# Sixteen-head cross-attention: the negated maxima added on DVE in place of PE's row products

## The edit

The spreading products now write the negated maxima to all 125 partitions of four banks, and ACT copies them into one tile of 125 x 4 x 224 for each sequence. The row products go. DVE adds the tile to each unit's scores on the way from PSUM to SBUF, and ACT takes the exponential in place. DVE's order in a sequence becomes: addition 0, the division of the sequence before, addition 1, then for each further unit a wave, its addition, a wave.

```diff
-        nrow = k.sb(st, "neg_max_rows", [D, 2, GS])
+        shift = k.sb(st, "neg_max_tile", [KW, 2, 4, GS])
...
                     for pair in range(2):
                         for g in range(4):
-                            mm = pe.matmul(k.bank(S_BANK, pair * R, (pair + 1) * R, p0=32 * g, p1=32 * g + 32),
-                                           bcast(nm[:, par, pair * 4 + g:pair * 4 + g + 1], 1, 32), k.ident[0:R, 0:R],
+                            mm = pe.matmul(k.bank(S_BANK + g, pair * R, (pair + 1) * R, p1=KW),
+                                           bcast(nm[:, par, pair * 4 + g:pair * 4 + g + 1], 1, KW), k.ident[0:R, 0:R],
                                            start=True, stop=True)
...
                     else:
-                        pe.wait_ge(exp_done, b * UNITS + u)
+                        pe.wait_ge(shifted, b * UNITS + u)
                     for j in range(2):
                         n = 2 * u + j
                         for g in range(4):
-                            pe.matmul(k.bank(S_BANK + g, 256 * j, 256 * j + GS, p1=KW), kt[group(g), par, n * KW:(n + 1) * KW],
-                                      qm[group(g), par, g * GS:(g + 1) * GS], start=True, stop=False)
-                        for g in range(4):
-                            mm = pe.matmul(k.bank(S_BANK + g, 256 * j, 256 * j + GS, p1=KW), ones[32 * g:32 * g + 1, :],
-                                           nrow[32 * g:32 * g + 1, par, :], start=False, stop=True)
+                            mm = pe.matmul(k.bank(S_BANK + g, 256 * j, 256 * j + GS, p1=KW),
+                                           kt[group(g), par, n * KW:(n + 1) * KW],
+                                           qm[group(g), par, g * GS:(g + 1) * GS], start=True, stop=True)
                     mm.then_inc(scores_ready, 1)
...
-                    act.copy(nrow[:, par, :], k.bank(S_BANK, 0, GS)).then_inc(rows_moved, 1)
+                    act.copy(shift[:, par], k.ps[0:KW, S_BANK:S_BANK + 4, 0:GS]).then_inc(rows_moved, 1)
 
                 def exps(b, u):
-                    act.wait_ge(scores_ready, b * UNITS + (u + 1))
-                    if since(b, 1) or u >= 2:
-                        act.wait_ge(summed, b * UNITS + (u - 1))
-                    act.activation(pt[:, u % 2], score_banks(), ACT.Exp).then_inc(exp_done, 1)
+                    act.wait_ge(shifted, b * UNITS + (u + 1))
+                    act.activation(pt[:, u % 2], pt[:, u % 2], ACT.Exp).then_inc(exp_done, 1)
...
+                def take_off(b, par, u):
+                    if u == 0:
+                        dve.wait_ge(rows_moved, b + 1)
+                    dve.wait_ge(scores_ready, b * UNITS + (u + 1))
+                    if since(b, 1) or u >= 2:
+                        dve.wait_ge(summed, b * UNITS + (u - 1))
+                    dve.tensor_tensor(pt[:, u % 2], score_banks(),
+                                      bcast(shift[:, par].rearrange("p g (j n) -> p g j n", j=1), 2, 2),
+                                      ALU.add).then_inc(shifted, 1)
...
                     own.restart()
+                    take_off(b, par, 0)
                     if since(b, 1):
                         finish(b - 1)
+                    take_off(b, par, 1)
+                    for u in range(2, UNITS):
+                        if more(b):
+                            read_tops(b + 1, 1 - par, 2 * u - 4)
+                        take_off(b, par, u)
+                        if more(b):
+                            read_tops(b + 1, 1 - par, 2 * u - 3)
                     if more(b):
-                        for w in range(WAVES):
-                            read_tops(b + 1, 1 - par, w)
                         negate(b + 1, 1 - par)
```

More of the change, by code:

```diff
@@ L999, in cross_attention16 @@
         names = ("filled", "wk_turned", "wk_kept", "ctx_in0", "ctx_in1", "q_masked", "k_ready", "k_moved", "v_ready", "v_moved",
-                 "tops_ready", "tops_read", "neg_ready", "rows_ready", "rows_moved", "scores_ready", "exp_done",
+                 "tops_ready", "tops_read", "neg_ready", "rows_ready", "rows_moved", "scores_ready", "shifted", "exp_done",
                  "summed", "out_read", "sp_turns", "own_v")
         with signals(nc, *names) as (filled, wk_turned, wk_kept, ctx_in0, ctx_in1, q_masked, k_ready, k_moved, v_ready, v_moved,
-                                     tops_ready, tops_read, neg_ready, rows_ready, rows_moved, scores_ready, exp_done,
+                                     tops_ready, tops_read, neg_ready, rows_ready, rows_moved, scores_ready, shifted, exp_done,
                                      summed, out_read, sp_turns, own_v), nc.Block() as block:
```

## What the kernel has to compute

```python
q = x @ Wq + bq                       # [32, 56, 128]
k, v = split(ctx @ Wkv + bkv)         # [32, 1500, 16 heads, 8] each
s = q_h @ k_h.T * 8 ** -0.5           # per head [56, 1500]
p = exp(s - max(s, -1))               # softmax over 1500 positions
o = (p @ v_h) / sum(p, -1)
x = x + concat(o) @ Wo + bo
```

## The kernel as it stood

| what | before |
|---|---|
| median of 3 executions | 4733.38 us (4730.12 to 4745.07) |
| the profiled execution | 4740.81 us, span 4739.0 us |
| first to last start of the exponentials of this layer | 2527.1 to 3700.7 us |
| PE busy in 3000 to 3400 us, granted clock | 368.88 us of 400, 0.99 |
| DVE busy in 3000 to 3400 us | 174.95 us of 400 |
| ACT busy in 3000 to 3400 us | 141.65 us of 400 |

### Profiler output for the unedited kernel

How to read it: one execution, slowest core, us unless ns; L and a number is a source line. 1 busy time by engine, 2 the same in 40 slices (tenths; PEclk the granted TensorE clock), 3 DMA queues, 4 the chain that set the end, 5 groups by cost and what they waited for, 6 DMA issues and landing times. The chain is left out here.

```text
span 4739.0 us, 84131 instructions
## 1 busy us (share of the span) xinstructions
PE 3967.9 (84%) x31843; PEld 2529.2 (53%) x31843; DVE 2442.8 (52%) x5102; ACT 1845.9 (39%) x2784; POOL 719.1 (15%) x669
## 2 busy tenths in 40 slices
PE   6998983279889997978988999999999677876898
PEld 2776762135457775535544555556555444543565
DVE  4778886722455553239953444444444444554443
ACT  4554651134434433452212333333333345554433
POOL 0444440000110000006630000000000111220100
PEclk7887876689989998989988999999999889888899
DMA  1221210001013331100000000000000000000254
GB/s 54 59 60 55 63 50 0 0 30 61 15 47 89 87 84 47 55 20 1 1 17 16 17 17 17 17 17 21 18 16 7 8 7 7 0 7 4 62 151 112
DMA packets 51709, 167.20 MB, mean 35 GB/s; under 512 B 18842, under 2 KB 20701, under 8 KB 51341
## 3 DMA queue, kind: packets, MB, share of 16 engines
q1 hardware_dynamic: 51469, 163.69, 12.1%
HBM read 162.41 MB, written 1.22 MB: 35 GB/s over the span
## 5 line engine op out<-in xcount | busy, mean ns | idle before, releaser
L1192 DVE TENSOR_REDUCE max_parts<-ps 112x3 f32<-112x1500 f32 x256 | 440.6, 1721 | 591.7 <-PE ps L1074 591.7
L1169 ACT ACTIVATE probs_t<-ps 125x1792 f32<-125x1792 f32 x192 | 319.5, 1664 | 507.7 <-PE ps L1098 507.7
L1074 PE MATMUL ps<-keys_t,q_masked 32*112 32x500 f32 x1536 | 289.0, 638 | 70.3 <-DVE max_parts L1192 68.8
L1095 PE MATMUL ps<-q_masked,keys_t 32*125 32x224 f32 x3072 | 325.2, 361 | 2.7 <-ACT probs_t L1169 1.8
L1098 PE MATMUL ps<-neg_max_rows,ones 1*125 1x224 f32 x3072 | 284.2, 353 | 0.0
L806 PE MATMUL ps<-ctx_t,q_ctx 97*112 97x500 f32 (+1 forms) x576 | 266.5, 600 | 4.7 <-ACT q_ctx L889 2.8
L1435 ACT ACTIVATE hidden<-ps,expert_w 128x448 f32<-128x448 f32 x272 | 172.5, 634 | 240.6 <-PE ps L1406 217.6
L959 DVE TENSOR_REDUCE max_parts<-ps 112x1 f32<-112x500 f32 (+1 forms) x288 | 194.4, 675 | 118.6 <-PE ps L806 112.4
L1109 PE MATMUL ps<-probs_t,values 125*32 125x224 f32 x3072 | 226.0, 367 | 32.5 <-issue 32.3
L1095 PEld LDWEIGHTS ps<-q_masked,keys_t 32*125 32x125 f32 x3072 | 202.1, 182 | 71.3 <-issue 53.6
L2137 PEld LDWEIGHTS ps<-join_norm,exps 112*125 112x125 f32 x1536 | 215.3, 229 | 41.8 <-issue 41.8
(11 more groups left out here) (419 smaller groups left out, 7563.1 us busy)
## 6 DMA issues: line engine op xcount, KB each, us to landing
ctx_t<-in_ctx_t SPq DMA_DIRECT2D x96, 562.5 KB, 5.0
ctx_r<-in_ctx_r SPq DMA_DIRECT2D x96, 509.2 KB
ctx_cols<-in_ctx_t SPq DMA_DIRECT2D x32, 562.5 KB, 4.2
gate_rows<-gates_l SPq DMA_DIRECT2D x16, 896.0 KB, 5.4
ctx_r<-in_ctx_r SPq DMA_DIRECT2D x96, 59.1 KB
expert_w<-in_L0f_e SPq DMA_DIRECT2D x9, 514.5 KB, 3.7
expert_w<-in_L1f_e SPq DMA_DIRECT2D x8, 514.5 KB, 3.6
enc_ff<-in_L2f_ff SPq DMA_DIRECT2D x4, 514.5 KB, 3.4
```

The lines of the kernel that those rows point to most:

```text
L1074: mm = pe.matmul(k.bank(MAX_BANK + i % 3, 0, K3, p1=R), qm[group(g), par, at:at + R], kt[group(g), par, c * K3:(c + 1) * K3], start=True, ...
L1095: pe.matmul(k.bank(S_BANK + g, 256 * j, 256 * j + GS, p1=KW), kt[group(g), par, n * KW:(n + 1) * KW], qm[group(g), par, g * GS:(g + 1) * G ...
L1169: act.activation(pt[:, u % 2], score_banks(), ACT.Exp).then_inc(exp_done, 1)
L1192: dve.tensor_reduce(parts[:, par, 3 * w:3 * w + 3], k.ps[0:R, MAX_BANK:MAX_BANK + 3, 0:K3], AX.X, ALU.max).then_inc(tops_read, 1)
```

## Forecast, written ahead of the run

The prediction took the PE-DVE ping-pong over three maximum banks to set the order. Waves +3.9, spread +1.1 to 1.5, last sums +0.7, score products -0.8: about +5 us a sequence, times 31 or 32, +155: 4890 us, range 4830 to 4940.

## Timing with the edit

Slower: a run takes 1.2% more time than it did.

The changed kernel takes 4788.44 us (median of 4 executions, 4781.21 to 4804.68), the kernel before 4731.76 us beside it: ratio 1.0116, 95% interval 1.0089 to 1.0144. It is slower by 57 us, 1.2%.

The account below looks back on a forecast made before the run.

Parts of the forecast that it names:

- row products gone, at the seam: Seam between sequences: the shorter score products on PE give back 0.8 us a sequence.
- spread to 125 partitions, with its copy: Seam: eight spreading products, no longer four side by side, cost +1.1 to 1.5 us on PE; larger copy hides behind keys.
- eight waves with four additions: Eight waves of a sequence: four additions replace four waits, about 26.4 us instead of 22.5, +3.9 us.
- last sums later: Seam: the last exponential starts after its addition, so the last sums end 0.7 us later.
- the exchange over the maximum banks: Steady 16-head stage: PE fills three banks, DVE reduces them in turn; a wave costs about 2.93 us, a unit 5.87.
- the addition takes 2.02 us and hides one refill of two: Steady unit: DVE's 1792-element addition, estimated 2.02 us, hides one PE refill; the other stays, making a unit 6.75 us.
- about +5 us a sequence, times 31 or 32: Whole stage: the sum of wave and seam costs per sequence, giving +155 us in all.
- The rival of the prediction, 4708 us: DVE's 532 us of wave waits absorb all six additions; only the seam's 0.8 us counts, 25 us gained; chance of faster 0.04.

## Looking back

### Why the prediction was right in direction and wrong in size

The forecast was 4890 us, between 4830 and 4940; the kernel took 4788 us. It became slower because DVE's additions lengthen DVE's side of an exchange in which PE and DVE wait for each other: with the additions left out of the changed kernel a sequence took 36.19 us, with them 39.27 us. What the change adds, less what the products took, is 3.52 us a sequence, 109 us over 31. The kernel lost only 57 us, because the shorter instruction list of PE ended a wait at each return to the start of its loop, worth 46.4 us over the stage. In the exchange PE fills three PSUM banks with a wave of scores and DVE reduces it, eight waves a sequence; the seam is the stretch from the last wave of one sequence to the first of the next. By sequence, from the distance between the starts of the two reductions that end the maxima:

| step | forecast, us | measured, us |
|---|---|---|
| row products gone, at the seam | -0.8 | 35.75 - 34.83: -0.92 |
| spread to 125 partitions, with its copy | +1.1 to 1.5 | 36.19 - 34.83: +1.36 |
| eight waves with four additions | +3.9 | 24.77 - 22.29: +2.48 |
| last sums later (measured: all that the additions add at the seam) | +0.7 | 3.08 - 2.48: +0.60 |
| sum | about +5 | 39.27 - 35.75: +3.52 |
| wait at the loop's return gone | not seen | 35.75 - 37.30, mean: -1.55 |

**Right: the exchange over the maximum banks sets the order, and the row products stand in PE's wait there.** With the products left out of the kernel before, the waves still follow every 2.93 us, as they do with them, and PE waits longer for DVE instead; only the 0.92 us at the seam is gained directly.

**Right: the addition takes 2.02 us and hides one refill of two.** It measured 2017 ns, and between two units one wait of 1.21 us is left.

**Wrong in size: the four additions cost 3.9 us over the eight waves.** The step added durations and "small gaps" between DVE's instructions to a unit of 6.75 us. In the trace successive ones overlap: a reduction of 1.72 us is followed after 1.63 us, an addition of 2.01 us after 1.94, and the unit came to 6.49 us. The forecast was also more than its own unit gives: four times its 0.85 us are 3.4, not 3.9. The waves took 24.77 us instead of 26.4.

**Wrong: "about +5 us a sequence, times 31 or 32".** The sum priced the removed products by their time on PE alone, 0.8 us at the seam, with all sequences alike, and put nothing for what their number costs. The sequences were not alike: before the change they took 35.75 us and 38.3 to 40.1 us by turns, because PE waited 2.5 us on average, 2.9 at most, at each return to the start of its loop. Over the 30 sequences between the first and the last the stage took 1118.86 us before, against 30 x 35.75 = 1072.5 us without the waits; so 13 returns cost 46.4 us, about 3.6 us each. The changed kernel took 1178.01 us, 39.27 us each. The difference of 59.2 us is 30 x 3.52 = 105.6 us lost and 46.4 us given back.

The range failed because both errors point the same way and are of one size, about 46 us (31 x 1.48 us too much a sequence, and the return). Without the part given back the change would have cost about 31 x 3.52 = 109 us, 4841 us; with the forecast +5 us a sequence and the part given back, 4890 - 46 = 4844 us. Either lies inside the range of 4830 to 4940 us; together they gave 4788 us.

That the list's length is the cause, and not some hand-over, is shown both ways. The kernel before with the row products left out took 4658.0 us and has no wait; with small products of zeros to the old length, which themselves cost no time in the sequences without a return, it took 4693.2 us, with 13 waits. The changed kernel, given the same products of zeros, went from 4788.4 us to 4839.6 us (1.0116 and 1.0202 times the kernel before), and the waits came back. With 956 matmuls and as many weight loads a turn in PE's records, 118 to 133 instruction packets come in 1100 us; with 764 of each, 8 to 14, none of them between 2800 and 3400 us. That the wait itself is for the packet that starts with it is argued from their order in time.

There was a hint in the rows that the prediction used: ahead of the division of one sequence DVE waited 5.50 us for the sums, and at the two seams before it 1.24 and 3.90 us. The prediction read that row for its duration alone. The 0.73 us that it took for the spreading products comes from the same disturbed seam, where the granted clock was 0.53; at the return before, with the clock at 1.00, they took 0.57 us.

**The rival of the prediction, 4708 us, fell.** It held that DVE's 532 us of waits ahead of the waves would take in all six additions of a sequence, 12.1 us. Seven of those waits in a sequence are refills of 1.21 us, which PE can only begin when DVE has read the banks; the eighth, some 9 us, is the seam, where the first two additions stand in a chain with the exponentials. Most of the additions did hide, but 3.08 us a sequence did not, about 92 us over 30.

A remainder: the stage differs by 59.2 us, the two profiled spans by 4787.3 - 4739.0 = 48.3 us. The changed kernel entered the stage 13.0 us earlier (first maxima at 2504.25 against 2517.22 us), in layers whose code is the same; the four kernels of the experiments entered it at 2508.07 to 2511.20 us, so the late one is the profiled execution of the kernel before. What delayed it is open.

### What to carry to other kernels

An engine's idle time in an exchange of two engines over one set of buffers is the other engine's turn; work put there is free only up to the length of that turn, and only in the turns it really overlaps. Here 12.1 us of additions a sequence cost 3.08 us.

Price what a change removes in instructions too, not in busy time alone: in a loop, look at the seam between turns for a wait with no releaser, compare the length of several turns, and look at whether instruction packets arrive in every turn. Here the row products were free in the steady part and cost 13 returns of about 3.6 us through their number.

Of the two halves of this change one was worth 1.8% (the products left out, 4658.0 us) and the other cost more than that (from there to 4788.4 us); timing them apart shows it at once.

### What the runs showed of the hardware

The wait at the loop's return depends on the length of PE's list. One turn of the kernel before (2965.85 to 3041.40 us) brings these instruction packets, and the two kernels with the products of zeros bring 9 a turn too:

```profile
q8 instruction: 9, 0.15, 0.8%
```

A turn of 764 matmuls and 764 weight loads (the changed kernel, 2976.64 to 3055.18 us) brings none. The Trainium skill, "Runtime: NRT & Kernel Launch", section "Instruction fetch mechanics", says that instructions are refilled in blocks of 16 KiB and that a taken branch whose target is not in the two pages then held waits for a fetch. The trace agrees on the block and on the place of the wait: 2.13 MB in 130 packets are 16.4 KB each, and the wait is at the loop's return. It does not agree on a window of two such blocks for PE, which repeats 1528 instructions a turn without a fetch. The same section gives PE room for 2048 instructions; 1912 matmuls and loads a turn were too many here and 1528 were not, with the waits and branches of the list not counted in the records. No run here shows where between the two counts the edge lies.

After such a wait, in which PE has no work, the granted clock can fall. The kernel before, two stretches that begin with the first product after a wait:

```profile
3117.97:3121.50 3.53, 3.52 (x48) 2.11 (x48) 0.24 (x1) 0.00 (x0) 0.00 (x0) 0.53 0.02 5
3043.69:3047.00 3.31, 3.31 (x51) 2.10 (x52) 1.33 (x3) 0.35 (x1) 0.00 (x0) 1.00 0.03 5
```

The column before the last two is the granted clock: 0.53 after a wait of 2.57 us, close to the lower level of 1.2 GHz, and 1.00 after one of 2.45 us. The return with the lower clock belongs to a sequence of 40.1 us, the other to one of 38.4 us. The length of the wait does not decide it: after one of 2.37 us (at 2968.06) the first group of eight products took 0.98 us, after the longest, 2.90 us (at 3569.61), 0.59 us. Against waits of 2.34 to 2.90 us a return costs 2.55 to 3.10 us of sequence time where the first products ran fast (six of 13), and 4.05 to 4.39 us where they ran slowly.

In the changed kernel with the products of zeros the returns also come in two lengths, 42.5 to 42.8 and about 46.1 us. There the first products ran slowly after all 13 waits (0.97 or 0.98 us), and the two lengths differ in how long the clock stayed down, as one return of each kind shows. The second stretch of four microseconds after the wait, first in a sequence of 46.2 us, then in one of 42.6 us:

```profile
2674.50:2678.50 4.00, 4.00 (x16) 3.40 (x16) 0.00 (x0) 0.91 (x1) 0.00 (x0) 0.50 0.00 0
2759.50:2763.50 4.00, 4.00 (x24) 2.35 (x27) 0.00 (x0) 1.26 (x2) 0.21 (x1) 1.00 0.00 0
```
